# A mixture-of-experts kernel whose combine is done by accumulating gathers in order of expert

### Which function is being tuned?

```python
scores = sigmoid(einsum('ed,btd->bte', gate_w, x)) + gate_b      # 16 experts
weights, indices = top_k(scores, 4)
weights = weights / weights.sum(-1, keepdims=True)
shared_out = silu(x @ w1_shared) * (x @ w3_shared) @ w2_shared   # hidden width 352
# for each token, over its four experts e:
#   silu((x @ w1_routed[e]) * (x @ w3_routed[e])) @ w2_routed[e], times the pair's weight, summed
out = layernorm(x + shared_out + routed_out)
```

### What does the change do?

- A row in DRAM is 520 values in place of 512: behind the token's 512 values it carries its four pair weights and its four expert numbers. `acc` becomes a view of `accx`, whose rows have that length.
- The positions of a token's four pairs are sorted by expert number (`by_e`), so that position k belongs to expert 12 + k or an earlier one.
- VectorE picks each row's weight by comparing the row's expert numbers with the block's expert (`block_weight`); ScalarE's eviction multiplies by it.
- The gathers add to `acc` in the DMA. Round k (one gather for each of 16 tiles) starts when expert 12 + k's last block and four more have been evicted; the last eviction count is raised by four when all stores have landed. VectorE's multiply-adds go away.
- `ys_dram` is filled with a copy of the input, in five copies, during the second batch's attention; `xs_dram` is filled in six copies in place of five.

```diff
+    ROW = D + 2 * TOPK
-    xs_dram = nc.dram_tensor("sorted_tokens_dram", (MAXB * P, D), f32, kind="Internal").ap()
+    xs_dram = nc.dram_tensor("sorted_tokens_dram", (MAXB * P, ROW), f32, kind="Internal").ap()
...
-                                                     in_=acc[:, t, :], in_offset=None).then_inc(sc_st[nb], 16)
+                                                     in_=rows[:, t, :], in_offset=None).then_inc(sc_st[nb], 16)
...
-            pool.wait_ge(blk_done, MAXB + 1)
-            for s in range(4):
-                pool.wait_ge(y_st[s], 16 * len(range(s, MAXB, 4)))
-            for n in range(TILES * TOPK):
-                nc.gpsimd.indirect_dma_start(out=grow[n], out_offset=None, in_=ys_dram,
-                                             in_offset=bass.IndirectOffsetOnAxis(ap=pos[:, n:n + 1], axis=0)
-                                             ).then_inc(g_ld[n // TOPK], 16)
+            for k in range(TOPK):
+
+                e = NE - TOPK + k
+                last = pool.value_load(tab[0:1, MAXB + 1 + e:MAXB + 2 + e], min_val=1, max_val=MAXB + 1)
+                pool.wait_ge(y_cp, last + 3)
+                nc.gpsimd.tensor_tensor(lw[:, 0:1], ones[:, :], ones[:, :], ALU.mult).then_inc(y_in, 1)
+                pool.wait_ge(y_in, k + 1)
+                pool.wait_ge(acc_ok, NBLK)
+                for t in range(TILES):
+                    if k:
+                        pool.wait_ge(g_ld[t], 16 * k)
+                    n = TOPK * t + k
+                    nc.gpsimd.indirect_dma_start(out=acc[:, t, :], out_offset=None, in_=ys_dram,
+                                                 in_offset=bass.IndirectOffsetOnAxis(ap=pos[:, n:n + 1], axis=0),
+                                                 compute_op=ALU.add).then_inc(g_ld[t], 16)
...
+            def copy_results(i):
+
+                n = min(TILES * P, MAXB * P - i * TILES * P)
+                src = hidden_states.rearrange("b t d -> (b t) d")[0:n, :].rearrange("(a r) d -> a (r d)", a=16)
+                act.dma_start(ys_dram[i * TILES * P:i * TILES * P + n, :].rearrange("(a r) d -> a (r d)", a=16), src).then_inc(ys_init, 16)
...
             def load_block(b):
-                act.dma_start(xring[b % 4], xs_dram[b * P:(b + 1) * P, :]).then_inc(xs_ld[b % 4], 16)
+                if b >= 4:
+                    act.wait_ge(w_ok, b - 3)
+                act.dma_start(xrows[b % 4], xs_dram[b * P:(b + 1) * P, :]).then_inc(xs_ld[b % 4], 16)
...
-                nc.scalar.activation(yring[b % 4], bank(4 + 3 * (b % 2)), ACT.Copy).then_inc(y_cp, 1)
+                act.wait_ge(w_ok, b + 1)
+                nc.scalar.activation(yring[b % 4], bank(4 + 3 * (b % 2)), ACT.Copy, scale=block_w[:, b:b + 1]).then_inc(y_cp, 1)
...
+            for b in range(MAXB - 4, MAXB):
+                act.wait_ge(y_st[b % 4], 16 * (b // 4 + 1))
+            nc.scalar.activation(warm[:, :], ones[:, :], ACT.Copy).then_inc(y_cp, 4)
...
+                dve.wait_ge(m_ok, nb + 1)
+
+                link(nc.vector.tensor_tensor(keys, mine, down_e.unsqueeze(1).to_broadcast([P, TPB, NE]), ALU.mult))
+                for t in range(TPB):
+                    last = nc.vector.max(top_v[:, t, :], keys[:, t, :])
+                link(last)
+                link(nc.vector.tensor_scalar(by_e[:, tiles, :], top_v[:, :, 0:TOPK], -1.0, float(NE), ALU.mult, ALU.add))
...
+            def block_weight(b):
+
+                dve.wait_ge(xs_ld[b % 4], 16 * (b // 4 + 1))
+                if b:
+                    dve.wait_ge(w_ok, b)
+                nc.vector.scalar_tensor_tensor(picked, xrows[b % 4][:, D + TOPK:ROW], block_e[:, b:b + 1], xrows[b % 4][:, D:D + TOPK],
+                                               ALU.is_equal, ALU.mult, accum_out=block_w[:, b:b + 1]).then_inc(w_ok, 1)
...
-            done = 0
             for n, pair in enumerate(NORM_PAIRS):
-                for k in range(TOPK):
-                    for t in pair:
-                        if k == 0:
-                            dve.wait_ge(g_ld[t], 16 * TOPK)
-                        else:
-                            dve.wait_ge(cb_ok, done - 1)
-                        nc.vector.scalar_tensor_tensor(acc[:, t, :], grow[TOPK * t + k], pk[:, t, k:k + 1], acc[:, t, :],
-                                                       ALU.mult, ALU.add).then_inc(cb_ok, 1)
-                        done += 1
-                for i, t in enumerate(pair):
-                    dve.wait_ge(cb_ok, done - 1 + i)
+                for t in pair:
+                    dve.wait_ge(g_ld[t], 16 * TOPK)
                     nc.vector.bn_stats(bst[:, t, :], acc[:, t, :]).then_inc(bst_ok, 1)
```

More of the change, by code:

```diff
@@ L55, in post_ln_attention_moe_kernel @@
     NWS = 4
+    ROW = D + 2 * TOPK
+    INIT_ROWS = TILES * P * D // ROW // 16 * 16
+    INIT_COPIES = -(-MAXB * P // INIT_ROWS)
     x_tiles = hidden_states.rearrange("b (t p) d -> (b t) p d", p=P)
@@ L79, in bank @@
             return ps[:, i * BLK:(i + n) * BLK]
-        R = sb("R", [P, 38 * 1024], f32r)
-        acc = sb("acc", [P, TILES, D])
+        R = sb("R", [P, 38 * 1024 + 32], f32r)
+        accx = sb("acc", [P, TILES * ROW])
         scratch = sb("scratch", [P, 4 * BLK])
@@ L102, in post_ln_attention_moe_kernel @@
         gb = sb("gb", [P, NE])
-        pk = sb("pk", [P, TILES, TOPK])
         pos = sb("pos", [P, TILES * TOPK], i32)
         tab = sb("tab", [1, MAXB + 1 + NE], i32)
-        iota_b = sb("iota_b", [1, MAXB + 1])
+        rows = accx[:, :].rearrange("p (t d) -> p t d", t=TILES)
+        acc = rows[:, :, 0:D]
+        row_w, row_e = rows[:, :, D:D + TOPK], rows[:, :, D + TOPK:ROW]
         def view(off, *dims):
@@ L159, in post_ln_attention_moe_kernel @@
         RHT = view(35840, 2, HC, P)
[L160 to L168, removed]
+        xrows = [R[:, 36864 + ROW * s:36864 + ROW * (s + 1)].bitcast(f32) for s in range(4)]
+        tcmp = R[:, 36864:36864 + (MAXB + 1) * NE].rearrange("p (b e) -> p b e", e=NE)
+        upper = accx[:, TB * ROW:TB * ROW + 8 * D]
+        base_p = upper.rearrange("p (s n) -> p s n", s=4)
+        wv_raw = upper[:, 0:KD * D].rearrange("p (k n) -> p k n", k=KD)
+        wp_raw = upper[:, KD * D:2 * KD * D].rearrange("p (k n) -> p k n", k=KD)
         final_p = scratch[:, :].rearrange("p (s t) -> p s t", s=2)
@@ L184, in post_ln_attention_moe_kernel @@
         every = crow[:, 192:256].bitcast(bf16)
-        top_v = crow[:, 256:384].rearrange("p (t k) -> p t k", t=TILES)
-        top_i = crow[:, 384:448].bitcast(u16).rearrange("p (t k) -> p t k", t=TILES)
-        top_f = crow[:, 448:512].rearrange("p (t k) -> p t k", t=TILES)
+        top_v = crow[:, 256:288].rearrange("p (t k) -> p t k", t=TPB)
+        top_i = crow[:, 288:304].bitcast(u16).rearrange("p (t k) -> p t k", t=TPB)
+        by_e = crow[:, 304:368].rearrange("p (t k) -> p t k", t=TILES)
+        keys = crow[:, 368:432].rearrange("p (t e) -> p t e", t=TPB)
+        iota_b = crow[:, 432:432 + MAXB + 1]
+        block_e = small[:, 0, HPAD:HPAD + MAXB + 1]
+        block_w = small[:, 1, HPAD:HPAD + MAXB]
+        picked = small[:, 1, HPAD + MAXB + 1:HPAD + MAXB + 1 + TOPK]
         gwt = GWT[:, :, :].rearrange("p k e -> p (k e)")
-        iota_e, iota_j = gwt[:, 0:NE], gwt[:, NE:2 * NE]
+        iota_e, iota_j, down_e = gwt[:, 0:NE], gwt[:, NE:2 * NE], gwt[:, 2 * NE:3 * NE]
         bstf = bst[:, :, :].rearrange("p t s -> p (t s)")
@@ L227, in post_ln_attention_moe_kernel @@
         pos_ok, tab_ok, zpad_ok = sem("pos_ok"), sem("tab_ok"), sem("zpad_ok")
-        xs_init = sem("xs_init")
+        xs_init, ys_init = sem("xs_init"), sem("ys_init")
         sc_st = [sem(f"sc_st{n}") for n in range(NBLK)]
@@ L239, in post_ln_attention_moe_kernel @@
         ht_ps, ht_hi, ht_lo = sem("ht_ps"), sem("ht_hi"), sem("ht_lo")
-        blk_done, y_cp = sem("blk_done"), sem("y_cp")
+        blk_done, y_cp, w_ok, y_in = sem("blk_done"), sem("y_cp"), sem("w_ok"), sem("y_in")
         y_st = [sem(f"y_st{s}") for s in range(4)]
         g_ld = [sem(f"g_ld{t}") for t in range(TILES)]
-        cb_ok = sem("cb_ok")
         out_ok, out_st = sem("out_ok"), sem("out_st")
@@ L497, in _ @@
                            allow_small_or_imprecise_dtypes=True).then_inc(iota_ok, 1)
-            nc.gpsimd.iota(iota_b[:, :], [[1, MAXB + 1]], base=0, channel_multiplier=0,
+            nc.gpsimd.iota(iota_b, [[1, MAXB + 1]], base=0, channel_multiplier=0,
+                           allow_small_or_imprecise_dtypes=True).then_inc(iota_ok, 1)
+            nc.gpsimd.iota(down_e, [[-1, NE]], base=NE, channel_multiplier=0,
                            allow_small_or_imprecise_dtypes=True).then_inc(iota_ok, 1)
@@ L506, in _ @@
             split_expert(0)
-            pool.wait_ge(xs_init, 16 * (TOPK + 1))
+            pool.wait_ge(xs_init, 16 * INIT_COPIES)
             pool.wait_ge(x1_ok, TILES)
@@ L564, in copy_rows @@
             def copy_rows(i):
-                rows = min(TILES * P, MAXB * P - i * TILES * P)
```

(67 more changed lines are left out.)

### What does the profiler show before the change?

The page is one execution under the profiler, slowest core; times in us unless marked ns, Lnnn a source line. Parts: engine busy times, 40 slices in busy tenths (PEclk is TensorE's granted clock), DMA queues, the critical chain, the costliest instruction groups (busy, mean ns, idle before and its releaser), DMA issues.

```text
span 1201.5 us, 17156 instructions
## 1 busy us (share of the span) xinstructions
PE 1067.5 (89%) x5689; PEld 933.3 (78%) x5689; DVE 467.2 (39%) x861; ACT 375.8 (31%) x701; POOL 543.2 (45%) x568
## 2 busy tenths in 40 slices
PE   7999999999999999895999999999999999995000
PEld 6888888888888877684899999999999999994000
DVE  4356334456443479231222222222222222221666
ACT  4234322243322243110333333333333333332111
POOL 3122300030030385778975397666899420001774
PEclk9999999999999999897999999999999999997555
DMA  6200564610050022555554365554556432212785
GB/s 194 97 10 1 166 211 140 228 36 1 20 202 1 23 80 75 206 208 201 169 161 146 110 182 164 152 152 144 166 178 185 122 99 74 85 54 72 232 249 182
DMA packets 81071, 155.38 MB, mean 129 GB/s; under 512 B 11824, under 2 KB 39472, under 8 KB 80160
## 3 DMA queue, kind: packets, MB, share of 16 engines
q1 hardware_dynamic: 47600, 58.59, 16.5%
q10 hardware_dynamic: 23152, 62.14, 15.2%
q0 software_dynamic: 10240, 33.56, 8.4%
HBM read 110.48 MB, written 64.49 MB: 146 GB/s over the span
## 4 chain that ended last, share of the span: by engine, by line
PE 80%; POOL 10%; DVE 4%; issue 4%; DMA 1%; ACT 1%; POOLq 0%; SPq 0%; ACTq 0%
PE ps L1150 71%; POOL R L532 5%; POOL sorted_tokens_dram L515 5%; PE ps L1473 3%; PE ps L1488 2%; PE ps L1316 1%; PE ps L1282 1%; PE ps L1156 1%; DVE R L803 1%; DVE acc L851 1%; DMA acc<-_attn_hidden_states_dram 0%; DVE acc L1131 0%; DMA R<-expert_rows_dram,pos 0%; DMA R<-sorted_tokens_dram 0%; DMA sorted_tokens_dram<-acc,pos 0%
## 5 line engine op out<-in xcount | busy, mean ns | idle before, releaser
L1150 PE MATMUL ps<-R 128*128 (+2 forms) x4683 | 1012.4, 370 | 14.9 <-DVE R L803 7.2
L1150 PEld LDWEIGHTS ps<-R 128*128 128x128 f32 (+1 forms) x4683 | 821.1, 190 | 131.4 <-issue 18.5
L803 DVE TENSOR_TENSOR R<-ps,R 128x512 fp32r<-128x512 f32 (+1 forms) x282 | 182.1, 651 | 446.2 <-ACT R L756 282.0
L470 POOL TENSOR_TENSOR R<-raw,ones 128x352 fp32r<-128x352 f32 (+2 forms) x176 | 149.9, 852 | 96.3 <-PE ps L1150 91.6
L472 POOL TENSOR_TENSOR R<-raw,R 128x352 fp32r<-128x352 f32 (+2 forms) x176 | 183.4, 1042 | 13.8
L433 POOL TENSOR_TENSOR R<-raw,ones 128x512 fp32r<-128x512 f32 x27 | 31.0, 1147 | 260.0 <-PE ps L1150 218.2
L532 POOL DMA_INDIRECT R<-expert_rows_dram,pos x64 | 64.0, 1001 | 153.7 <-DMA expert_rows_dram<-scratch 134.5
L542 ACT ACTIVATE R<-ps 128x512 fp32r<-128x512 f32 x124 | 70.9, 596 | 99.2 <-PE ps L1316 47.6
L737 ACT ACTIVATE R<-ps 128x512 fp32r<-128x512 f32 x79 | 47.3, 599 | 162.0 <-PE ps L1473 162.0
L515 POOL DMA_INDIRECT sorted_tokens_dram<-acc,pos x64 | 62.8, 982 | 32.4 <-issue 19.2
L763 ACT ACTIVATE scratch<-ps 128x512 f32<-128x512 f32 x79 | 47.3, 599 | 90.7 <-PE ps L1150 90.7
(11 more groups left out here) (121 smaller groups left out, 466.7 us busy)
## 6 DMA issues: line engine op xcount, KB each, us to landing
raw<-in_L_ffn_w_routed_dram SPq DMA_DIRECT2D x128, 176.0 KB, 2.4
R<-sorted_tokens_dram ACTq DMA_DIRECT2D x79, 256.0 KB, 2.7
expert_rows_dram<-scratch ACTq DMA_DIRECT2D x79, 256.0 KB, 2.3
raw<-in_L_ffn_w_routed_dram SPq DMA_DIRECT2D x32, 256.0 KB, 3.0
acc<-_attn_hidden_states_dram SPq DMA_DIRECT2D x24, 256.0 KB, 4.3
raw<-in_L_attn_c_attn_w_dram SPq DMA_DIRECT2D x18, 256.0 KB, 6.0
out_dram<-acc SPq DMA_DIRECT2D x16, 256.0 KB, 3.6
sorted_tokens_dram<-_attn_hidden_states_dram ACTq DMA_DIRECT2D x1, 3840.0 KB, 13.8
```

The costliest lines, as they stand in the source:

```text
L470: nc.gpsimd.tensor_tensor(hi, src, ones[0:rows, :].to_broadcast([rows, width]), ALU.mult).then_inc(fw_hi, 1)
L803: nc.vector.tensor_tensor(dst, src, hi.bitcast(f32), ALU.subtract).then_inc(done, 1)
L1150: ins = nc.tensor.matmul(dst, lhs(a), rhs(b_), start=first and i == 0, stop=last and i == 2)
```

### How long did it take before?

| what | value |
|---|---|
| time, median of 3 runs | 1202.05 us (1202.04 to 1205.78) |
| the profiled execution | 1203.29 us, span 1201.5 us |
| PE busy | 1067.5 us (89%) |
| DVE busy | 467.2 us (39%) |
| ACT busy | 375.8 us (31%) |
| POOL busy | 543.2 us (45%) |
| L515, the scatter: 64 indirect DMAs on POOL | 62.8 us busy, 982 ns each |
| L532, the gather: 64 indirect DMAs on POOL | 64.0 us busy, 1001 ns each |
| L1131, multiply and add of a gathered tile on DVE | 64 of 749 ns |
| share of the chain that ended last | PE 80%, POOL 10%, DVE 4%, issue 4% |

### What was expected?

TensorE was to bound the kernel until the last block, then the norm on VectorE: 1105 + 7 x 2.37 + 5 = 1127 us, with about 5 us of sorting added on the path; predicted 1133 us, range 1124 to 1152.

### Did it help?

New time over old: 0.951, so faster.

The changed kernel takes 1143.43 us (median, 1143.18 to 1146.7) where the kernel before takes 1202.7 us on the same chip: ratio 0.951, 95% interval 0.9489 to 0.9531. The profiled execution has a span of 1141.9 us, 59.6 us less than before.

A forecast was written before the change was run, and what follows sets the result against it.

The forecast's parts named there:

- The main cause: Tail after the last block: about 100 us of the 1201.5 us span; three quarters of the gathers move beside full TensorE.
- That even the last round starts while blocks behind the last one in use still run: End of the block loop: about 72 of 79 blocks fill, so the last 16 gathers start some 20 us early.
- The pace of a gather that adds: Last gathers on GpSimd: they land near 1106 us at today's pace, near 1120 us if the add halves it.
- The feared case: Accumulating gathers run one after another: 64 x 3.84 = 246 us from about 1000 us, ending near 1255 us; slower 0.05.
- That the norm on VectorE bounds the tail: Tail behind the loop: the norm, in order on VectorE, sets the end at 2.37 us a pair, to 1127 us.
- Its starting point: Start of the norm: ScalarE's first square root waits for the last stores and a table load, to about 1105 us.
- The added work ahead of the blocks: Before the scatter: sorting the chosen experts adds about 5 us on the path; rows of 2080 bytes may slow the scatter slightly.
- The estimate: Sort in the router: four maxima take 0.60 us; with product, subtraction and waits 1.2 us, four times, about 5 us.
- taking the extra copies to fall where the queues are idle: Copies that fill the DRAM buffers: they fall where the queues are idle; no time was put for them.
- That the blocks themselves don't slow down: Block loop: TensorE sets the time, 6.9 us a block; gathers go where GpSimd idles, the weight pick off TensorE's path.

### Why the prediction held, and which of its terms were off

**The main cause, forecast rightly.** The kernel gained 59.6 us of span because the 64 gathers no longer stand behind the last block. Between the last eviction and the end it spent 100.6 us before and 30.9 us after. With the same accumulating gathers all held back to the end the kernel took 1245.36 us, 43 us more than before the change; so the overlap is the whole gain, and it pays for a dearer gather as well. The range of 1124 to 1152 us held the measured 1143.43 us, 10 us above the 1133 us forecast. These 10 us are not misses that cancelled: the blocks ended 10.2 us later in place of about 5, the norm started about 2 us later behind them than put, and the gathers held the end up by 3.2 us, all the same way.

**That even the last round starts while blocks behind the last one in use still run: right, its lead was mis-sized.** It was put some 20 us ahead of the end of the blocks, by an average filling of 72 blocks; 73 were in use, and it started 11.2 us ahead of the last eviction (1099.83 against 1111.04 us). Held back to the end by itself, this round made the kernel take 1156.99 us, so the early start of the last 16 gathers is worth 13.6 us.

**The pace of a gather that adds: wrong size.** It was taken as today's pace, or half of it for the landing near 1120 us. Measured, GpSimd needs 1.55 us in place of 0.95 us for each, issues them 1.86 us apart in place of 1.25 us, and the last lands after 8.4 us in place of 3.8 us, at 1136.1 us. With plain gathers in the same places the issue cost fell back to 0.95 us. So the pace lay between the two that were taken; that the last landing came 16 us behind 1120 us is the later start of the round, at 1099.83 us in place of about 1081 us. The feared case, in which accumulating gathers run one after another at their landing time, didn't come: they were issued 1.86 us apart with a median landing of 7.2 us, so several were under way at once. Its 1255 us were loosely added as well, as 246 us from about 1000 us make 1246 us.

**That the norm on VectorE bounds the tail: this step failed, by a little.** The gathers bound it: the norm waited 0.6 to 1.35 us for each of the last three tiles, and the chain that ended last runs through the last gather. The norm is the next limit, close behind: with gathers that don't add it ends the chain, and the tail behind the last eviction is 27.7 us in place of 30.9 us. Its starting point was also set too early. The first square root came 6.1 us after the last eviction began (1111.04 to 1117.13 us: the last store landing until 1115.62 us, then a table load of 1.28 us), where about 4 us had been put. It is the store that took longer, 3.9 us in place of 2.0 us before; in the run with all gathers held back, with none beside it, it landed in 2.1 us.

**The added work ahead of the blocks: mis-sized, about 5 us forecast, 9.1 us measured.** Three kernels that changed only the gathers, with the same code ahead of the blocks, began their first block at 567.90 to 569.50 us in place of 569.91 us, so the 9.1 us carry up to 2 us of variation between runs. Of these 9.1 us, 0.4 us lie before the router. The sort is 4.0 us of router time, 1.0 us for each of four blocks of tokens, where 1.2 us had been put; alone in the kernel before it cost 4.1 us (1206.07 against 1201.94 us). The estimate was near although the row read for it is another: the 0.60 us are the search for the indices (FIND_INDEX8), and four maxima (MAX8) take 0.41 us.

Another 2.2 us of the 9.1 us lie between the first scatter positions and the first block, where the scatter's 64 issues run from 480.69 to 563.99 us, 2.2 us longer than before. With the sort alone and rows of 2048 bytes this stretch stayed as before (88.3 us), so it isn't the sort; whether the rows of 2080 bytes do it was not tried apart.

The remaining 2.5 us were missed by taking the extra copies to fall where the queues are idle. The loads of the shared weights land there in 7.5 us in place of 2.8 us (medians), GpSimd's split of the first routed expert ends about 7 us later and so lies beside 18.8 us of the router in place of 12.0 us, and VectorE's operations beside it take longer. With the copies issued earlier it lay beside 11.9 us, and the router took 27.9 in place of 30.4 us. But there their issue held up ScalarE ahead of the second batch's scores by 3.1 us, a load of attention weights came late, and the time stayed at 1144.33 us.

**That the blocks themselves don't slow down: right.** From the first block to the last eviction are 541.1 us after, 540.6 us with all gathers held back and 540.1 us before, though the DMA share in their last stretch went from 0.20 to 0.81.

### What carries over to other kernels?

A serial tail of gathers can move beside a full TensorE if its rows are ordered so that they become ready in turn, here by expert number; look for a stretch where the issuing engine and the DMA are idle. Price the new form of a transfer, not the old one: here an accumulating gather cost 1.6 times the issue of a plain one and landed later, which hides for the rounds that overlap and shows only in the last, by 3.2 us, as the norm ends close behind. Count also what the reordering adds ahead of the overlapped stretch, and look at what a copy that fills a buffer delays, even where the queues seem idle: the loads behind it, and the engine that issues it.

### What did the runs show of the hardware that had not been expected?

An accumulating gather of 128 rows of 2 KB costs GpSimd 1.55 us where the plain one costs 0.95 us. The software queue's packets, of the kernel after and then of the kernel with plain gathers (packets, MB, share of 16 engines):

```profile
q0 software_dynamic: 14336, 33.82, 12.7%
```

```profile
q0 software_dynamic: 10240, 33.82, 8.8%
```

The bytes are the same; the 64 gathers that add have 4096 packets more, 64 each. It isn't a cost of sharing with the blocks: with all of them behind the blocks they were still 1.86 us apart.

VectorE's small operations take up to several times longer while GpSimd splits weights. The VectorE timeline of the kernel after, the same comparison in the third and the fourth block of tokens:

```profile
466.60 1.49 DVE L1041 TENSOR_TENSOR small<-acc,GWT 128x256 f32<-128x256 f32 x1
...
471.35 0.42 DVE L1041 TENSOR_TENSOR small<-acc,GWT 128x256 f32<-128x256 f32 x1
```

The first lies beside GpSimd's last split (466.53 us, 1.27 us long) and ends 0.3 us behind it; the second lies behind all splits. In the kernel before, the same comparison took 1.51 us beside a split and 0.42 us behind. The Trainium skill, page "SBUF — State Buffer", section "Who interferes with whom", states that a VectorE instruction with two inputs in SBUF contends with a GpSimd instruction that reads SBUF. By that rule the first of these waits for the split, and the trace agrees, 1.49 against 0.42 us.
